# Two attention loops: pairs of row tiles unrolled in the program, or repeated by the engines' own loop instruction

## The diff under test

The functions that run over the pairs in the two attentions (each is called by TensorE, VectorE and ScalarE) keep the first and the last pair as straight code and put the nine between into the loop instruction: three pairs per iteration and three iterations in layer 0, one pair per iteration and nine iterations in layer 1. Wait values and tile offsets of these pairs are computed from the loop's register. Four instructions that do nothing (`nop`) are added, to which the preceding waits attach.

```diff
@@ over_units, layer 0 attention
-    for i in range(NPAIR):
-        pair(i, i)
+    pair(0, 0)
+    with eng.Fori(0, (NPAIR - 2) // LB) as m:
+        for r in range(LB):
+            pair(m * LB + (r + 1), r + 1)
+    pair(NPAIR - 1, NPAIR - 1)
@@ ScalarE, rows_of, layer 0
                     act.wait_ge(fo_done[s], number)
+                act.nop(nofuse=True)
                 for k in range(H):
                     act.activation(ROWS[0:3 * H, b, k, :], FP[F2ROW:F2ROW + 3 * H, bass.ds((i * 2 + b) * P, P)],
@@ VectorE, leaky, layer 0
                 dve.wait_ge(fo_done[s], number)
+                dve.nop(nofuse=True)
                 dve.scalar_tensor_tensor(lg[:, unit.turn, c0:c0 + cn], f1s[:, h, c0:c0 + cn], F2S[:, bass.ds(i * 2 + b, 1), h],
@@ over_blocks, layer 1 attention
-    for i in range(NPAIR):
+    blocks(0)
+    with eng.Fori(1, NPAIR - 1) as i:
         blocks(i)
+    blocks(NPAIR - 1)
```

## What the kernel has to compute

```python
# layer 0 attention (4 heads of 64)
logits = f1[:, None, :] + f2[:, :, None]
w = leaky_relu(logits, 0.2); neg = where(adj != 0, w * adj, -inf)
e = where(adj != 0, exp(neg - max(neg)), 0)
out = einsum('hnm,hmo->hno', e / sum(e), support)
# layer 0 feed-forward: 16 experts, the best 2 of each row
# layer 1 attention
scores = einsum('hnd,hmd->hnm', qh, kh) * SCALE + graph_bias * adj
scores = where(adj == 0, -1e9, scores)
out = softmax(scores) @ vh @ Wout + bout
# layer 1 feed-forward: 30 steps of tanh, silu, layernorm, matmul
```

## Where the time went without the edit

| | |
|---|---|
| median of 3 runs | 2720.47 us (2717.86 to 2721.04) |
| profiled execution | 2721.04 us, span 2719.3 us, 57625 instructions |
| TensorE (PE) busy | 2484.3 us, 91% |
| TensorE weight loads (PEld) busy | 2028.3 us, 75% |
| VectorE (DVE) busy | 2036.2 us, 75% |
| ScalarE (ACT) busy | 1612.2 us, 59% |
| GpSimd (POOL) busy | 1471.6 us, 54% |

### Its profile

One profiled execution on the slowest core, in us unless ns is written; L12 is line 12 of the kernel. 1 busy time (PEld: TensorE's weight loads), 2 busy tenths in 40 slices (PEclk: granted clock), 3 DMA queues, 4 the chain that ended last, 5 costly groups with the idle time before them and its releaser, 6 DMA issues. The chain is left out here.

```text
span 2719.3 us, 57625 instructions
## 1 busy us (share of the span) xinstructions
PE 2484.3 (91%) x20186; PEld 2028.3 (75%) x20187; DVE 2036.2 (75%) x4258; ACT 1612.2 (59%) x3050; POOL 1471.6 (54%) x1747
## 2 busy tenths in 40 slices
PE   6799999999974999097999999999689999999999
PEld 5377777777774998084777777777578888888888
DVE  5899999999945443787777777777667777777776
ACT  1577777777730332154666666666467777777775
POOL 6477677767551555432111122111288888888886
PEclk9799999999976999598999999999889999999999
DMA  2011111111054222300111111110000000000001
GB/s 99 21 42 42 63 42 43 42 63 43 22 187 155 69 71 64 116 26 29 61 42 42 42 42 42 44 61 22 7 1 0 0 0 0 0 0 0 0 0 41
DMA packets 43919, 114.82 MB, mean 42 GB/s; under 512 B 5621, under 2 KB 29918, under 8 KB 37982
## 3 DMA queue, kind: packets, MB, share of 16 engines
q1 hardware_dynamic: 38174, 97.16, 10.2%
q0 software_dynamic: 5568, 15.21, 1.8%
HBM read 99.21 MB, written 13.15 MB: 41 GB/s over the span
## 5 line engine op out<-in xcount | busy, mean ns | idle before, releaser
L2134 PE MATMUL f_pm<-f_wl,f_yt 128*128 128x256 f32 x2640 | 625.8, 380 | 0.0
L2134 PEld LDWEIGHTS f_pm<-f_wl,f_yt 128*128 128x128 f32 x2640 | 477.7, 191 | 51.3
L1079 POOL TENSOR_TENSOR ADJ<-ADJ,a_off 128x2708 f32<-128x2708 f32 x22 | 131.2, 5961 | 542.7 <-DVE ADJ L1157 542.7
L541 POOL TENSOR_SCALAR a_off<-ADJ 128x677 bf16<-128x677 f32 x84 | 268.3, 3215 | 216.1 <-DMA ADJ<-in_adj 201.7
L118 POOL TENSOR_SCALAR f_yy<-f_th,f_rs 128x255 f32<-128x255 f32 x660 | 366.9, 570 | 21.8 <-POOL f_rs L113 21.8
L1984 DVE SCALAR_TENSOR_TENSOR f_gg<-f_th,f_pm 128x512 f32<-128x512 f32 x319 | 219.1, 687 | 176.7 <-ACT f_th L2078 175.7
L518 ACT COPY a_wt<-a_tp 128x512 f32<-128x512 f32 x528 | 256.3, 565 | 158.4 <-PE a_tp L724 158.3
L1137 DVE CUSTOM_DVE_ANT_0 a_sc<-a_qk,ADJ 128x1024 f32<-128x1024 f32 (+1 forms) x264 | 288.0, 1092 | 31.9 <-PE a_qk L1235 30.8
L2078 ACT ACTIVATE f_th<-f_pm 128x512 f32<-128x512 f32 x319 | 190.5, 597 | 200.2 <-PE f_pm L2134 200.2
L1102 ACT ACTIVATE a_sc<-a_sc,a_mx 128x1024 f32<-128x1024 f32 (+1 forms) x264 | 277.7, 1052 | 45.2 <-DVE a_mx L1142 45.2
L626 DVE CUSTOM_DVE_ANT_0 a_lg<-a_lg,ADJ 128x2708 f32<-128x2708 f32 x88 | 293.9, 3340 | 8.2 <-DVE a_lg L616 8.0
(11 more groups left out here) (295 smaller groups left out, 4604.9 us busy)
## 6 DMA issues: line engine op xcount, KB each, us to landing
ADJ<-in_adj SPq DMA_DIRECT2D x44, 1354.0 KB, 5.8
W<-in_L_ffn_w SPq DMA_DIRECT2D x32, 512.0 KB, 9.6
m_got<-YD SPq DMA_DIRECT2D x6, 768.0 KB, 10.3
out<-X SPq DMA_DIRECT2D x21, 128.0 KB
X<-in_x SPq DMA_DIRECT2D x3, 768.0 KB, 9.2
XD<-XF SPq DMA_DIRECT2D x3, 768.0 KB
m_b<-in_L_ffn_b SPq DMA_DIRECT2D x1, 2048.0 KB, 10.6
m_rows<-XD,SLOT POOLq DMA_INDIRECT x58, 2.8
```

What stands on the lines that cost most here:

```text
L541: pool.tensor_scalar(off[:, b, cols], adj[:, b, cols], 0.0, HUGE, ALU.is_equal, ALU.mult).then_inc(off_done[b], 1)
L2134: mm = pe.matmul(out, yt[:, g, r, k, :], wl[:, k, :], start=(k == 0), stop=(k == KD - 1))
```

## On the chip

The edit cost 0.62% of the run time.

| | before | after |
|---|---|---|
| median | 2720.76 us (2717.86 to 2722.01, 4 runs) | 2739.38 us (2734.53 to 2740.8, 4 runs) |
| ratio to before | | 1.0062, 95% interval 1.0048 to 1.0076 |
| profiled execution | 2721.04 us, span 2719.3 us | 2733.8 us, span 2732.0 us |
| instructions in the profile | 57625 | 59677 |
| busy PE / PEld / DVE / ACT | 2484.3 / 2028.3 / 2036.2 / 1612.2 us | 2485.0 / 2025.9 / 2026.6 / 1612.4 us |

The change made the kernel slower by 0.6%, 18.6 us by the medians. The engines do the same work. The profile counts 2052 more instructions, which are register, branch and empty ones, and the span is 12.7 us longer.

The account below looks back on a forecast made before the run. The prediction took TensorE to bound both attentions, with VectorE close behind in layer 0. Loop boundaries and register work summed to +10 to +34 us; it took +18, giving 2738 us, between 2722 and 2785.

Parts of the forecast that it names:

- 12 boundaries, 3 to 12 us: Both attentions' loops: 3 + 9 = 12 added loop boundaries on every engine, 3 to 6 us, or 12 at 1 us per return.
- register work: Both attentions: computing waits and addresses before TensorE's transposes and in VectorE's chain costs 0.05 to 0.15 us per head, 7 to 22 us.
- The way to the other side: Both attentions: a loop saves hidden straight-line fetch time, a quarter of some 45 us won, about 2709 us; chance of faster 0.06.

## Afterwards

### Why the prediction was right, and where its parts were not

The total was right: 2738 us forecast, 2739.38 us measured, +17.5 against +18.6 us. That it came so close is in part luck: parts that were too large and parts that were missing made up for each other.

**The main cause.** The kernel is slower because layer 0's attention, where TensorE and VectorE are both nearly full (296.57 and 287.50 us of 300 before), now runs as a loop with a long body: each jump back stops the engines, and VectorE's wait values are computed between two operations that follow each other directly. All of the loss is in that stage, whose last result came 14.4 us later in the trace. With its code straight again and three empty instructions taken out, the kernel took 2720.97 us, the time of before (2720.43 us on the same chip), although layer 1 still had its loop.

The loss has three parts. By the length of the stage in the traces (635.3 us before) they are: straight code with the empty instructions, 638.6 us, +3.3; TensorE and ScalarE put in the loop as well, 646.4 us, +7.8; VectorE in the loop too, 650.0 us, +3.6. By the medians, each against the kernel before timed with it, the same steps are +4.5, +7.0 and, as the changed kernel was measured twice (18.6 and 15.5 us above before), +7.2 or +4.1 us. The traces of the last two steps differ in the clock. With VectorE straight it fell behind both jumps, which cost 1.2 us each (the same work took 6.6 instead of 5.4 us); in the changed kernel's trace it fell behind neither. At an equal clock an estimate for the two steps is 7.8 - 2.4 = 5.4 and 3.6 + 2.4 = 6.0 us. So the jumps and VectorE's part are about equal, and the empty instructions come third. The second step also holds ScalarE's loop, which no run takes out alone. The traced execution of the changed kernel is one of its fastest (2733.8 us); where the slower ones, up to 2740.8 us, lose the rest no trace shows.

**Step: "12 boundaries, 3 to 12 us".** The sum was near, its reasoning was not. Layer 1's loop, with nine trips, cost nothing (713.9 us for the stage, 713.3 before). The two loops have eight and two jumps back, and only the two count. Each stopped TensorE for 2.5 to 2.8 us and VectorE for 3.3 to 3.5 us; 5.3 us of TensorE's time. What counts is not the number of jumps but the length of the body. With layer 0 straight and layer 1's nine trips of one pair regrouped into three trips of three, the kernel went from 2724.05 to 2736.51 us, and TensorE stood still twice, for 3.9 and 3.2 us. The instruction queue that carries the most shows what goes with it: in 600 us of layer 1 it moved 0.80 MB of straight code, 0.13 MB with the short body, 0.88 MB with the long one. A short body is kept; a long one is loaded again each trip. That the jump stops because the start of the body is not there yet is the reading that fits, not one that a run isolates. The boundary of the last stage's loop (0.47 us without a weight load) that the prediction took as its unit is that of a short body, so it said nothing on layer 0.

**Step: register work, "0.05 to 0.15 us per head in 72 heads of each layer, 7 to 22 us".** The place in VectorE's chain was named rightly for layer 0. There 0.23 to 0.33 us of idle time appeared once per head between the maximum and the next logits chunk, against 0.03 us before, and the weight loads' wait for VectorE rose from 15.0 to 23.3 us in 600. With VectorE alone back in straight code it fell to 17.0 us and the kernel to 2731.0 us. With only the wait for the next head's buffer moved under the 3 us mask, VectorE's idle time put down to issue fell from 21.9 to 7.4 us, and the kernel took 2731.8 us. What VectorE's part cost layer 0 is 3.6 to 7.2 us, its stops at the jumps among them: 0.05 to 0.1 us for each of 72 heads, within the price per head, as only a part of the gap reached the time. The sum was too large because it was charged to both layers: in layer 1, where VectorE is busy 234 of 300 us, no cost shows. The other half of the step, register work in TensorE's sequencer before the transposes, did not show: without the jumps its weight loads waited 12.6 us there (18.4 less 5.8), 13.5 before.

**Missing: the nops.** The prediction said that no arithmetic and no wait was removed and gave the added empty instructions (`nop`) no price. In straight code layer 0's three cost 3.3 us of its time (ratio 1.0017, interval 1.0007 to 1.0026): the wait in front of the mask rose from 0.17 to 0.24 us, in a chain where VectorE had 4% of slack.

**Missing: the clock.** Of the ten jumps back over a long body in these traces, seven were followed by a stretch with the granted clock at 0.50 to 0.65 over 4 us. In the regrouped layer 1 loop, of the 11.2 us that the stage lost, 7.1 were the two stops, and about 3.8 the work behind them that ran at the lower clock (4.01 and 5.17 us for what takes 2.67). In the changed kernel's two traces the clock fell after one jump of four, for 1.0 us.

**The way to the other side**, idle issue time that a loop would save, did not happen: before layer 0's products it was 32.2 us before and 31.3 us after in 600 us. Loading straight code had cost nothing that a loop could give back. The price given to this rival was also too small: it took some 45 us for both layers, which is twice the 22.4 us read in 400, while the whole stages have 35.5 and 36.3 us.

Open are how the 0.25 us per head divides between the register instruction and the taking of the waits, how the 3.3 us divides among the three empty instructions, what ScalarE's loop costs, and how long VectorE's body may be. The changed kernel's executions spread from 2734 to 2741 us; the seven above 2735.9 us have the lower mean clock (0.951 to 0.953 against 0.954), but none near 2739 us has a trace. A layer 0 loop with a short body could not be had, because its three logits buffers only repeat their order after three pairs.

### What to carry to other kernels

In this kernel the loop instruction was free where TensorE's body had 1272 matmuls and weight loads and VectorE had slack, and dear where the body had some 3800. Read the instruction queues' bytes with and without the loop: a loop that moves as many as straight code is loaded again on each trip, and each jump back of the two such loops here stopped TensorE for 2.45 us or more. Shorter bodies with more trips are the way to regroup such a loop, not the other way. In a chain where the engine is 96% busy, take waits and their register values while a long operation still runs, and count each empty instruction that carries a wait. Before a wait of TensorE is compared between two traces, compare the counts of matmuls and weight loads.

### What the runs showed of the hardware

- A jump back over some 3800 TensorE instructions stopped TensorE for 2.45 to 3.9 us and, in layer 0, VectorE for 3.1 to 3.5 us; a jump back over 1272 cost nothing that the stage's length shows.
- In 600 us of layer 1 the larger instruction queue moved 0.80 MB of straight code, 0.13 MB with the short body, 0.88 MB with the long one.
- After seven stops of 2.45 to 3.9 us the granted clock fell to 0.50 to 0.65 over a stretch of 4 us, and after three of 2.49 to 2.77 us it stayed at 1.00. A fall cost 1.0 to 1.2 us in layer 0, and some 1.3 and 2.5 us in layer 1, by the same work at either clock.
- A nop that carries the waits in front of VectorE's mask raised the idle time there from 0.17 to 0.24 us.
